# GpSimd's row scatters in another order: some in each scan tile, none ahead of the tail's first inverse root

## What was changed

In the scans of groups 0 to 2 every tile now issues two scatters of the group before, and in the last scan every tile, the fourth too, issues three (before: none in the scans of groups 0 to 2, and two in each of the first three tiles of the last). The six scatters ahead of the tail's first root are gone. Behind the second root, the residual sum and the two roots of the front of group g+2 come the scatters up to the 18th (ten, or six in the last tail); the last six stand where the remainder stood, behind the third root. Group 0 has no group before it and issues none.

```diff
                     if g == 0 and t < 2:
                         front_root(1, t)
 
-                    if g + 1 == GROUPS and t + 1 < TILES:
-                        scatter(g - 1, range(2 * t, 2 * t + 2))
+                    n = 2 if g + 1 < GROUPS else 3
+                    scatter(g - 1, range(n * t, n * t + n))
                 gate(TILES - 1)
 
             def tail_and_front(g, f):
 
-                done = 0 if f is not None else 2 * (TILES - 1)
-                scatter(g - 1, range(done, done + TOP))
                 pool.wait_ge(s_sumsq.sem, s_sumsq.of(g))
                 inverse_root(2, sumsq[:], 1.0 / INNER, g, t_var, t_rstd, 1)
                 pool.wait_ge(t_mv.sem, t_mv.of(g, TILES))
...
                 if g + 2 < GROUPS:
                     front_root(g + 2, 0)
                     front_root(g + 2, 1)
+                done = 2 * TILES if f is not None else 3 * TILES
+                scatter(g - 1, range(done, 3 * TOP))
                 pool.wait_ge(t_mv.sem, t_mv.of(g, 2 * TILES))
                 inverse_root(4, mv[:, 3, :, 1], 1.0, g, t_var, t_rstd, 3)
-                scatter(g - 1, range(done + TOP, TOP * TILES))
+                scatter(g - 1, range(3 * TOP, TOP * TILES))
```

## What the kernel has to compute

```python
x = x + attn(layernorm(x))        # attn(h) = h + out_proj(gated scan of conv(in_proj(layernorm(h))))
x = x + xattn(layernorm(x), ctx)  # softmax(x @ ctx.T) @ ctx
x = x + ffn(layernorm(x))
# in ffn(xf):
scores = softmax(xf @ gate_w.T)
_, idx = top_k(scores + gate_b, 6)
xb = zeros((64, 128, 256)).at[se, pos].set(xf[tok], mode='drop')   # rows sorted by expert
...
y = zeros_like(xf).at[tok].add(contrib * wf[:, None])
return y + silu(xf @ ws1.T) * (xf @ ws3.T) @ ws2.T
```

## Where the time went without the edit

| | before |
|---|---|
| time, median of 3 | 571.09 us (568.0 to 572.94) |
| the profiled execution: time, span | 568.15 us, 566.3 us |
| PE busy | 442.3 us (78%) |
| DVE busy | 295.6 us (52%) |
| ACT busy | 214.8 us (38%) |
| POOL busy | 240.6 us (42%) |
| the 96 row scatters | 99.6 us of POOL, 1037 ns each |
| chain that ended last | PE 28%, issue 21%, POOL 20%, DVE 13% |
| row scatters in that chain | 9% |
| mean granted TensorE clock | 0.844 of full speed |

### One profiled run, no edit

One profiled execution on the slowest core, in us unless ns is written; L12 is line 12 of the kernel. 1 busy time (PEld: TensorE's weight loads), 2 busy tenths in 40 slices (PEclk: granted clock), 3 DMA queues, 4 the chain that ended last, 5 costly groups with the idle time before them and its releaser, 6 DMA issues.

```text
span 566.3 us, 8409 instructions
## 1 busy us (share of the span) xinstructions
PE 442.3 (78%) x2099; PEld 298.1 (53%) x2099; DVE 295.6 (52%) x945; ACT 214.8 (38%) x575; POOL 240.6 (42%) x222
## 2 busy tenths in 40 slices
PE   0887979799999799899979989967781099998700
PEld 0344747654676475456757546755441087775500
DVE  5566755589953558884472796522541034443300
ACT  0566425355834427474334657032300022322200
POOL 3003541220344615764540768660677325554400
PEclk9995969689799959979986997995597589999855
DMA  8244521144001110100100010010005757788616
GB/s 279 81 155 146 186 94 46 37 141 160 22 1 49 58 38 5 24 1 1 40 0 0 6 22 2 0 39 1 2 3 147 229 137 216 205 236 223 154 18 130
DMA packets 37091, 47.22 MB, mean 83 GB/s; under 512 B 10199, under 2 KB 32004, under 8 KB 36576
## 3 DMA queue, kind: packets, MB, share of 16 engines
q1 hardware_dynamic: 28432, 42.38, 23.9%
q0 software_dynamic: 8624, 4.43, 4.8%
HBM read 29.07 MB, written 36.16 MB: 115 GB/s over the span
## 4 chain that ended last, share of the span: by engine, by line
PE 28%; issue 21%; POOL 20%; DVE 13%; SPq 7%; ACT 4%; DMA 4%; POOLq 1%; DVEq 0%; ACTq 0%
POOL expert_rows L629 9%; PE bank L1380 4%; PE bank L1391 4%; POOL state L653 3%; SPq L455 3%; PE bank L1545 2%; POOL xdec L641 2%; POOL y_off L648 2%; POOL rstd L596 2%; PE bank L1353 2%; DVE stats L931 2%; PE bank L1399 2%; PE bank L1692 2%; PE bank L1562 2%; DVE xl L940 1%
## 5 line engine op out<-in xcount | busy, mean ns | idle before, releaser
L629 POOL DMA_INDIRECT expert_rows<-xf,slot_i x96 | 99.6, 1037 | 28.2 <-issue 27.6
L979 DVE SCALAR_TENSOR_TENSOR conv<-raw,conv_w_s,conv 128x512 f32<-128x512 f32 x60 | 44.7, 750 | 20.1 <-ACT conv L753 18.6
L641 POOL TENSOR_TENSOR xdec<-xdt,e_end 128x512 f32<-128x512 f32 x16 | 19.7, 1230 | 65.7 <-DVE xdt L1029 36.9
L594 POOL TENSOR_SCALAR var_eps<-mv 128x4 f32<-128x4 f32 x16 | 4.9, 304 | 94.3 <-DVE mv L934 94.3
L1391 PE MATMUL bank<-xnt,w_in_s 128*128 128x512 f32 x80 | 43.1, 682 | 0.9 <-ACT xnt L734 0.9
L801 ACT ACTIVATE m_s<-bank,cum 128x128 f32<-128x128 f32 x128 | 35.0, 399 | 20.3 <-PE bank L1457 20.3
L648 POOL TENSOR_TENSOR y_off<-y_off,zs 128x512 f32<-128x512 f32 x16 | 23.4, 1464 | 44.3 <-DVE y_off L1097 44.2
L904 ACT ACTIVATE xdec<-bank 128x256 f32<-128x256 f32 x28 | 10.8, 386 | 64.3 <-PE bank L1680 64.3
L694 POOL DMA_INDIRECT out<-zs,tab_s x13 | 20.1, 1547 | 33.1 <-DVE zs L1335 19.6
L1496 PE MATMUL bank<-xdt,m_s 128*128 128x64 f32 x256 | 31.3, 276 | 0.7 <-DVE m_s L1101 0.7
L1680 PE MATMUL bank<-cs,y_off 128*128 128x128 f32 x44 | 10.3, 320 | 27.3 <-DMA y_off<-expert_rows 27.3
(11 more groups left out here) (198 smaller groups left out, 1022.2 us busy)
## 6 DMA issues: line engine op xcount, KB each, us to landing
expert_rows<-blank SPq DMA_DIRECT2D x13, 642.0 KB, 3.9
m_s<-w_main SPq DMA_DIRECT2D x16, 496.0 KB, 3.9
y_off<-expert_rows SPq DMA_DIRECT2D x22, 160.5 KB, 2.4
raw<-w_main SPq DMA_DIRECT2D x6, 496.0 KB, 3.4
conv<-w_main SPq DMA_DIRECT2D x6, 496.0 KB, 3.8
x_s<-x SPq DMA_DIRECT2D x4, 512.0 KB, 3.6
second_sum<-blank SPq DMA_DIRECT2D x4, 512.0 KB, 4.6
out<-o_s SPq DMA_DIRECT2D x4, 512.0 KB, 3.0
```

Source lines behind the costliest of these rows:

```text
L629: pool.indirect_dma_start(out=rows_dram, out_offset=bass.IndirectOffsetOnAxis(ap=slot_i[:, b, t, k:k + 1], axis=0), in_=xf[:, b, t, :], in ...
L641: pool.tensor_tensor(per_head(xdec[:, t, :]), per_head(xdt[:, t, :]), heads(e_end[:, t, :]), ALU.mult).then_inc(s_xdec.sem, 1)
L979: dve.scalar_tensor_tensor(out=conv[:, c, :], in0=raw[:, c, j:j + GROUP], scalar=conv_w_s[:, c, j:j + 1], in1=conv[:, c, :], op0=ALU.mult, ...
```

## Measured

Run time went up by 1.2%.

The change made the kernel slower. The median of six runs is 578.48 us (576.11 to 580.15) against 570.43 us (568.0 to 575.59) for six runs of the kernel before, run beside it: +8.05 us. The ratio is 1.0123, with a 95% interval of 1.0076 to 1.0171. The profiled execution took 579.93 us, with a span of 578.1 us. Runs over 1.5% above the fastest of the same kernel count as slow and are left out of medians and ratios; this met one run, of 581.8 us, in the last experiment.

A forecast was written before the change was run, and what follows sets the result against it. POOL's in-order queue was taken to set when VectorE gets its inverse roots. From 571.1 us: -2.4 (first roots), +10 (second group's third root), +2 (last group) gave 581 us, range 575 to 587 us.

The forecast's parts named there:

- Ten scatters delay the third root by 10.7 us: Second group's tail: ten scatters start only after the front roots, third root comes 10.7 us later; put at +10 us.
- hidden under TensorE's projections: Second group's tail: TensorE's projections until 221.1 us hide at most some 2 us of the third root's delay.
- The third group's ten scatters are free: Third group's tail: no front roots stand ahead of the ten scatters, so they fit into idle time.
- The first roots give back 1.2 us each: Second and third groups' tails: six scatters fewer ahead of the first root win 1.2 us each, -2.4 us.
- The last group costs 2 us on balance: Last group: third scatter per scan tile costs about 1.3 us in one tile, less elsewhere; tail loses six scatters; +2 us.
- The strongest way to no slowdown: Second group: work behind the delayed third root has slack before the next scan, leaving only first-root gains, some 568 us.

The follow-up runs named there:

- the last experiment: Changed kernel with the second tail's ten scatters right behind the residual sum, ahead of the two front roots: 572.57 us, ratio to before 1.0055.

## Review

### Why the prediction was right

The forecast was 581 us, within 575 to 587 us, and slower; 578.48 us was measured. The mechanism was right. That the total came so close has some luck in it: one gain was put 1.4 us too high, and 1.6 us came back in stretches that the forecast left out.

**The main cause of the slowdown is one position in POOL's queue.** In the tail of the second group, the change lets POOL first wait for the two inverse roots of a later group's front, and then issue ten row scatters, ahead of the third inverse root that VectorE needs. First to third root took 37.49 us in place of 27.31 us. The kernel before with only these ten scatters moved there took 578.16 us beside 570.52 us, and the changed kernel with only this root put ahead of them 569.28 us. Both directions agree, and the scatters in the scan tiles, absent in the slow one of these two and present in the fast one, are not its cause.

- *Ten scatters delay the third root by 10.7 us, of which about 10 us reach the end.* Right. From the second of the two front roots to the third root it took 10.71 us more (3.10 us became 13.81 us); against the tail's first root the third came 10.18 us later, and the next scan began 9.88 us later against it (54.41 us became 64.29 us). Most of the ten scatters cost what the trace before gave, 0.97 us and a gap of 0.30 us. VectorE has its work in order behind this root, so its wait grew from 1.35 to 12.10 us. Up to 2 us of this were allowed for as hidden under TensorE's projections; only 0.30 us stayed hidden. TensorE did start its next work 1.62 us sooner behind the root (1.82 us after the root's start in place of 3.44 us), but its sixteen routing matmuls then took 3.51 us in place of 1.90 us (granted clock 0.52 in this stretch, 1.00 before). The Trainium skill, page "TensorE: Matmul & The Clock Gate", section "Architectural detail: the array is 16× 32×32, not 1× 128×128", calls GPSIMD's queue strict first in, first out within each of its cores. The trace agrees: the root's input was complete at 218.39 us and the root began at 229.19 us, behind the last scatter.
- *The third group's ten scatters are free.* Right: no front roots stand ahead of them there, they ended at 318.77 us, and POOL then stood idle 3.73 us until the root's input came.
- *The first roots give back 1.2 us each, 2.4 us in all.* Too much: the stretches from scan start to first root changed by -1.01 and +0.03 us, together -0.98 us. One part is a misreading: the third group's root had waited only 0.73 us beyond its input before, so 1.96 us were there to be won. The other part lies in the third scan, where the sum of squares came 41.03 us after the scan's start in place of 40.36 us. The scatters in its tiles are not what did it: the changed kernel with the second tail's third root put ahead of the ten scatters has the same ones, and its two stretches changed by -1.14 and -0.83 us. The traces of the two kernels part at the second state sum of that scan, which came 10.58 us after its start against 9.73 us. VectorE waited for TensorE there, and TensorE's granted clock from the fifth to the tenth us was 0.79 against 1.00. Why the clock rose later isn't settled.
- *The last group costs 2 us on balance.* Right: +1.99 us from its scan's start to its first root, and 2.24 us less when its order alone was put back. With a third scatter per tile VectorE waits for POOL at the state sum of every tile but the first (3.31, 3.30 and 6.02 us). The two sides of the balance are larger than the sum suggests: the sum of squares came 40.02 us after the scan's start in place of 35.49 us, and the root's wait beyond it fell from 2.63 to 0.09 us. Part of the 4.53 us is the fourth tile, where three scatters now stand ahead of the last gating product: it began at 385.15 us, 3.82 us after its input was there.
- *The strongest way to no slowdown, slack behind the third root, would have given 568 us.* It didn't come: the stretch from that root to the next scan took 26.80 us, against 27.10 us before.

The terms as measured are -1.0 + 9.9 + 2.0 = 10.9 us, against -2.4 + 10 + 2 = 9.6 us forecast (27.31 + 27.10 us became 37.49 + 26.80 us for the middle one). In the trace 1.6 us come back in later stretches that the forecast left out, 1.32 us of it in the third tail, which gives 9.3 us for the two profiled executions, where the medians differ by 8.05 us. The third tail's gain goes with TensorE's clock and not with the order of the scatters. From its first to its third root it took 25.39 us at a mean granted clock of 0.80 in the changed kernel, and 25.40 us at 0.80 in that kernel with the last group's order put back. With the second tail's third root put ahead of its ten scatters, and the third tail's order as changed, it took 26.75 us at 0.74; before the change it was 26.71 us at 0.74. Why the clock differed isn't settled.

### What to carry to other kernels

When filler work is put into an in-order queue, look at what stands in front of it as well as behind it: an instruction that waits uses up the idle time, and the filler then runs ahead of the next instruction that somebody needs. In this kernel the 10.70 us of idle time lay ahead of two roots, and moving ten scatters from behind those roots to ahead of them changed the time from 578.48 to 572.57 us. The best place of the three was behind the last root that another engine waits for (569.28 us): sixteen scatters ran there, and POOL's next work, 24.65 us after that root's end, still found 3.29 us of idle time ahead of it.

Taking six scatters (7.7 us of POOL time) away from in front of a root is worth only what the root waits beyond its input: 1.23 us in the second group.

### What the runs showed of the hardware

- After TensorE's wait, its granted clock was low while it went back to work. In the kernel after, stretches of the second tail (TensorE's wait, then the work behind it, then the rest up to the next scan; columns: stretch and its length, busy time and count of each engine, granted clock, DMA share, GB/s):

```profile
221.28:231.01 9.73, 0.00 (x0) 0.00 (x1) 0.47 (x2) 0.60 (x1) 7.54 (x10) 0.72 0.03 2
231.01:239.58 8.57, 8.43 (x28) 6.10 (x29) 7.21 (x25) 5.99 (x15) 6.38 (x6) 0.52 0.02 2
239.58:255.99 16.41, 15.51 (x77) 8.37 (x75) 14.76 (x79) 8.71 (x22) 0.01 (x1) 1.00 0.09 19
```

  Of the two levels (1.2 and 2.4 GHz) 0.52 means nearly all at the lower one, after 9.73 us without a matmul. In the kernel before the granted clock was 1.00 in the 5.08 us that followed its projections (221.13 to 226.21 us), and the sixteen routing matmuls took 1.90 us in place of 3.51 us. The matmuls' longer time, 1.61 us, is about what TensorE had won by starting 1.62 us sooner behind the third root: from that root to the next scan the kernel after took 26.80 us against 27.10 us.

- A scatter is not always 0.97 us. In the first tile of the second scan, kernel after, the two scatters took 2.02 and 1.76 us while VectorE computed products of 128x1024 elements (timeline of all engines):

```profile
154.22 2.06 DVE L1101 TENSOR_TENSOR m_s<-m_s,gm 128x1024 f32<-128x1024 f32 x1
155.40 2.02 POOL L629 DMA_INDIRECT expert_rows<-xf,slot_i  x1 [0.20 <-issue]
...
157.40 1.20 DVE L1101 TENSOR_TENSOR m_s<-m_s,gm 128x1024 f32<-128x1024 f32 x1
157.72 1.76 POOL L629 DMA_INDIRECT expert_rows<-xf,slot_i  x1 [0.30 <-issue]
```

  All 96 took 102.2 us in place of 99.6 us. That VectorE's work is what slows them is only seen side by side; no run took it away.

- A scatter's row on POOL isn't its transfer: in the kernel before the last one began at 444.76 us, and the chain that ended last then shows 4.79 us until its rows had landed. The Trainium skill, page "Perfetto Trace Analysis", section "DMA Instruction — SWDGE (GPSIMD)", says that such a row ends when the descriptors are written, not when the data has moved; the trace agrees, with 0.97 us for a row and 4.79 us to landing.
